# Eight heads a step instead of four in one attention, with 32-row score products in four banks

**Profiler page.** One profiled execution on the slowest core, in us unless ns is written; L12 is line 12 of the kernel. 1 busy time (PEld: TensorE's weight loads), 2 busy tenths in 40 slices (PEclk: granted clock), 3 DMA queues, 4 the chain that ended last, 5 costly groups with the idle time before them and its releaser, 6 DMA issues.

```text
span 1251.5 us, 16413 instructions
## 1 busy us (share of the span) xinstructions
PE 899.1 (72%) x5314; PEld 615.3 (49%) x5314; DVE 679.1 (54%) x1762; ACT 382.3 (31%) x931; POOL 322.8 (26%) x375
## 2 busy tenths in 40 slices
PE   5888788869688865877269979799888644236661
PEld 3455454546576654775246546455445322125551
DVE  1454188732366654534346857668696787662222
ACT  1222122213011111221046766657566333111110
POOL 2100000000121110540542424405422122126773
PEclk8887699969788895898599989989899556557886
DMA  5000500000000004596400000000000910113446
GB/s 204 1 0 0 149 11 0 0 10 1 1 1 0 0 10 150 185 297 196 158 1 2 10 0 0 8 0 2 7 1 2 389 61 1 68 37 67 77 76 134
DMA packets 30562, 72.48 MB, mean 58 GB/s; under 512 B 6792, under 2 KB 17737, under 8 KB 28878
## 3 DMA queue, kind: packets, MB, share of 16 engines
q1 hardware_dynamic: 22062, 56.61, 12.9%
q0 software_dynamic: 8448, 15.21, 6.3%
HBM read 57.63 MB, written 14.17 MB: 57 GB/s over the span
## 4 chain that ended last, share of the span: by engine, by line
issue 34%; PE 26%; DVE 17%; POOL 13%; DMA 5%; ACT 3%; SPq 1%; POOLq 0%; DVEq 0%; ACTq 0%
PE psum L1245 3%; PE psum L1742 3%; POOL scratch L1667 3%; POOL attn_region L1646 2%; PE psum L1716 2%; DMA ffn_region<-in_f_experts_dram 2%; PE psum L880 1%; DVE attn_region L1941 1%; POOL scratch L2628 1%; POOL l_sums L2636 1%; POOL scratch L822 1%; POOL scratch L1354 1%; PE psum L1770 1%; POOL attn_region L1653 1%; PE psum L1254 1%
## 5 line engine op out<-in xcount | busy, mean ns | idle before, releaser
L1861 ACT ACTIVATE attn_region<-attn_region 128x256 f32<-128x256 f32 x256 | 126.8, 497 | 39.7 <-DVE attn_region L1946 38.7
L1941 DVE CUSTOM_DVE_ANT_0 attn_region<-psum,attn_region 128x256 f32<-128x256 f32 x256 | 93.2, 420 | 32.7 <-PE psum L1742 31.0
L1742 PE MATMUL psum<-attn_region 64*128 64x512 f32 (+1 forms) x320 | 106.9, 659 | 2.6 <-POOL attn_region L1646 1.6
L199 POOL TENSOR_TENSOR ln_rstd<-ln_mv,minus_half 128x2 f32<-128x2 f32 x20 | 13.9, 697 | 344.3 <-DVE ln_mv L183 334.2
L1295 DVE SCALAR_TENSOR_TENSOR scratch<-scratch,psum 128x256 f32<-128x256 f32 x36 | 15.2, 421 | 131.9 <-ACT scratch L1282 131.9
L1750 PEld LDWEIGHTS psum<-ident,attn_region 128*128 128x128 f32 x320 | 35.1, 142 | 61.5 <-issue 44.6
L1871 ACT ACTIVATE scratch<-psum 128x512 f32<-128x512 f32 x80 | 46.6, 583 | 47.7 <-PE psum L1750 47.7
L574 PE MATMUL psum<-ffn_region,xT 128*128 128x512 f32 x128 | 60.5, 620 | 0.7 <-ACT xT L214 0.7
L1754 PE MATMUL psum<-ident,attn_region 128*128 128x128 f32 x320 | 49.2, 277 | 13.2 <-DVE scratch L1957 13.0
L2636 POOL DMA_INDIRECT l_sums<-ffn_region,scratch x32 | 50.6, 1582 | 28.0 <-DVE ffn_region L2761 21.1
L1667 POOL TENSOR_TENSOR scratch<-attn_region 128x512 f32<-128x512 f32 x16 | 20.4, 1277 | 131.5 <-ACT attn_region L1865 131.0
(11 more groups left out here) (386 smaller groups left out, 2077.5 us busy)
## 6 DMA issues: line engine op xcount, KB each, us to landing
ffn_region<-in_f_experts_dram SPq DMA_DIRECT2D x33, 384.0 KB, 5.1
attn_region<-in_f_experts_dram SPq DMA_DIRECT2D x4, 3072.0 KB, 20.1
l_expert_rows<-prob SPq DMA_DIRECT2D x16, 256.0 KB, 4.6
ffn_region<-in_f_w_dram SPq DMA_DIRECT2D x1, 2048.0 KB, 11.9
attn_region<-in_l_wo_dram SPq DMA_DIRECT2D x1, 2048.0 KB, 15.1
l_rows<-scratch SPq DMA_DIRECT2D x2, 1024.0 KB, 5.0
attn_region<-in_l_w_dram SPq DMA_DIRECT2D x1, 1536.0 KB, 6.9
ffn_region<-in_f_gate_dram SPq DMA_DIRECT2D x1, 1408.0 KB, 5.8
```

What stands on the lines that cost most here:

```text
L1742: ins = pe.matmul(l2_sc[u % 2][:, n * BANK:(n + 1) * BANK], l2_qT[rows, c, j * P:(j + 1) * P], keys, start=True, stop=True)
L1861: ins = act.activation(l2_prob[:, u % LAG, g * S:(g + 1) * S], l2_prob[:, u % LAG, g * S:(g + 1) * S], ACT.Exp, bias=l2_neg[:, u % LAG, g: ...
L1941: st.mark(dve.tensor_tensor_reduce(out=l2_prob[:, u % LAG, g * S:(g + 1) * S], in0=l2_sc[u % 2][:, g * S:(g + 1) * S], in1=l2_mask[:, j, : ...
```

**Old kernel.**

| what | value |
|---|---|
| median of 3 runs | 1252.15 us (1246.05 to 1259.24) |
| the profiled execution | 1253.42 us, span 1251.5 us |
| busy over the span | TensorE 899.1 us (72%), VectorE 679.1 (54%), ScalarE 382.3 (31%), GpSimd 322.8 (26%) |
| third attention, from its first score product to its end | 643 to about 971 us |
| its four batches | 643 to 725, 725 to 808, 808 to 892, 892 to 971 us |
| second batch, 83 us | TensorE busy 72.91 us, VectorE 57.21, ScalarE 53.16, GpSimd 30.24, granted TensorE clock 0.97 |
| one of the four q and k projections of a batch (eight instructions) | 1.92 us on the chain |

**Task.**

```python
def _L2_xattn_ref(hidden_states, attention_mask, adapter, Wq, Wk, Wv, Wo, gate):
    ...
    bsz, q_len, hid = hidden_states.shape
    n_heads = gate.shape[1]
    head_dim = hid // n_heads
    inv_sqrt_d = 1.0 / math.sqrt(head_dim)

    def split_heads(x, length):
        return x.reshape(bsz, length, n_heads, head_dim).transpose(0, 2, 1, 3)
    q = split_heads(hidden_states @ Wq, q_len)
    k = split_heads(hidden_states @ Wk, q_len)
    v = split_heads(hidden_states @ Wv, q_len)
    cos, sin = _rope_tables(q_len, head_dim, q.dtype)
    q = q * cos + _rotate_half(q) * sin
    k = k * cos + _rotate_half(k) * sin
    scores = jnp.einsum('bhqd,bhkd->bhqk', q, k) * inv_sqrt_d
    scores = scores + attention_mask
    scores = jnp.maximum(scores, jnp.finfo(scores.dtype).min)
    w = jax.nn.softmax(scores.astype(jnp.float32), axis=-1).astype(q.dtype)
    attn_output = jnp.einsum('bhqk,bhkd->bhqd', w, v)
    adapter_len = adapter.shape[1]
    a_k = split_heads(adapter @ Wk, adapter_len)
    a_v = split_heads(adapter @ Wv, adapter_len)
    a_scores = jnp.einsum('bhqd,bhkd->bhqk', q, a_k) * inv_sqrt_d
    a_scores = jnp.tanh(gate) * jax.nn.softmax(a_scores.astype(jnp.float32), axis=-1).astype(q.dtype)
    attn_output = attn_output + jnp.einsum('bhqk,bhkd->bhqd', a_scores, a_v)
    attn_output = attn_output.transpose(0, 2, 1, 3).reshape(bsz, q_len, hid)
    return attn_output @ Wo
```

**Modification.** A step now holds eight heads of 256 keys (2,048 score columns in four banks, made by four products of 32 rows, one per group of 32 channel rows), or all 32 heads of 64 context keys, so a tile has five steps. The scores have one set of four banks; probabilities, queries, mask and wide values have two buffers. Turning, evacuating and weighing go by quarters of a step: ScalarE evacuates the quarters 0 and 2, VectorE 1 and 3, and each quarter is weighed into one 32-row group of the output. ScalarE runs both halves of the next step's exponentials before it evacuates quarter 2. The hardware loop is unrolled; the last sums and the result of a batch are done within the first steps of the next; diagonal keys have half the size; the steps that quantise the next layer's weights are spread over the batches. Most removed lines stand in the listing above and are left out here.

```diff
-        QC = P // (HQ * HD2)
-        NQ = H2 // HQ
+        NQ = P // (HQ * HD2)
         W = HQ * HD2
-        SELF = C * HQ
-        CROSS = C
-        TU = SELF + CROSS
+        SELF, TU = C * 2, C * 2 + 1
         BU = TB * TU
-        LAG = 4
...
-        l2_kdiag = attn_region.take([P, C, HQ, 2, S])
-        l2_akdiag = attn_region.take([P, C, H2 // C, SK])
-        l2_vwide = attn_region.take([P, W + TB * H2 * W])
-        l2_mask = attn_region.take([P, TB, S])
-        l2_qT = attn_region.take([P, C, S])
+        l2_kdiag = attn_region.take([P, C, HQ, S])
+        l2_akdiag = attn_region.take([P, C, HQ, SK])
+        l2_vwide = attn_region.take([P, 2, VW])
+        l2_mask = attn_region.take([P, 2, TB, S])
+        l2_qT = attn_region.take([P, 2, C, S])
-        l2_prob = attn_region.take([P, LAG, 1024])
-        l2_probT = scratch.take([P, 2, 8, P])
+        l2_prob = attn_region.take([P, 2, NQ, BANK])
+        l2_probT = scratch.take([P, NQ, BANK // P, P])
...
-        l2_sc = [bank(1, 2), bank(3, 2)]
+        l2_sc = [bank(1 + g) for g in range(NQ)]
         l2_pt_ps = [bank(5), bank(6)]
         l2_o_ps = bank(7).rearrange("p (a c q) -> p a c q", a=2, c=C)
         l2_repT_ps = bank(0)
         l2_y_ps = bank(0)[:, 0:D]
...
+        SCORE0, SHIFT0, EXP0, TURN0, PV0, O0, Y0 = 2 * NT + 1, 2 * NT + 1, 2 * NT, 2 * NT + 1, NT + 1, NT + 1, 2 * NT
...
+            def scores(u):
+                b, j, k = u // BU, u % BU // TU, u % TU
+                if u:
+                    pe.wait_ge(s_shift, SHIFT0 + 2 * u)
+                if u % BU == 0:
+                    pe.wait_ge(s_l2_rot, 2 * b + 3)
+                if j == 0:
+                    pe.wait_ge(s_l2_diag, 6 * b + (k + 1 if k < SELF else 6))
+                for g in range(NQ):
+                    rows = slice(W * g, W * g + W)
+                    if k < SELF:
+                        c, half = k // 2, k % 2
+                        ins = pe.matmul(l2_sc[g], l2_qT[rows, b % 2, c, j * P:(j + 1) * P],
+                                        l2_kdiag[rows, c, 2 * half:2 * half + 2, :].rearrange("p a k -> p (a k)"), start=True, stop=True)
+                    else:
+                        for c in range(C):
+                            ins = pe.matmul(l2_sc[g][:, c * HQ * SK:(c + 1) * HQ * SK], l2_qT[rows, b % 2, c, j * P:(j + 1) * P],
+                                            l2_akdiag[rows, c, :, :].rearrange("p h k -> p (h k)"), start=True, stop=True)
+                ins.then_inc(s_score, 1)
+            def turn_probs(u, g):
+                n = NQ * u + g
+                pe.wait_ge(s_exp, EXP0 + 2 * u + g // 2 + 1)
+                if n >= 2:
+                    if n % 2 == 0:
+                        pe.wait_ge(s_pt, TURN0 + n // 2)
+                    else:
+                        pe.wait_ge(s_pt_b, n // 2)
+                for t in range(BANK // P):
+                    ins = pe.transpose(l2_pt_ps[n % 2][:, t * P:(t + 1) * P], l2_prob[:, u % 2, g, t * P:(t + 1) * P], ident[:, :])
+                ins.then_inc((s_ptT, s_ptT_b)[n % 2], 1)
+            def weigh(n):
+                if n < 0:
+                    return
+                u, g = n // NQ, n % NQ
+                b, j, k = u // BU, u % BU // TU, u % TU
+                if n % 2 == 0:
+                    pe.wait_ge(s_pt, TURN0 + n // 2 + 1)
+                else:
+                    pe.wait_ge(s_pt_b, n // 2 + 1)
+                if k == 0 and g == 0:
+                    pe.wait_ge(s_l2_v_out, b + 1)
+                    pe.wait_ge(s_o, O0 + TB * b + j)
+                rows = slice(W * g, W * g + W)
+                for a in range(2):
+                    for e in range(2):
+                        turned = l2_probT[:, n % NQ, 2 * a + e, :]
                         if k < SELF:
...
+                            c, h = k // 2, 2 * (k % 2) + a
+                            at = W * (1 + e * H2 + 16 * c + HQ * g + h) - HD2 * h
+                            ins = pe.matmul(l2_o_ps[rows, 0, c, :], l2_vwide[:, b % 2, at:at + W], turned,
+                                            start=(h == 0 and e == 0), stop=(h == HQ - 1 and e == 1))
                         else:
...
+                            at = W * (1 + 8 * a + 2 * g + e) - 2 * HD2 * e
+                            ins = pe.matmul(l2_o_ps[rows, 1, a, :], l2_avwide[:, b % 2, at:at + W], turned,
+                                            start=(e == 0), stop=(e == 1))
+                ins.then_inc(s_pv, 1)
...
+            scores(0)
+            for u in range(B * BU):
+                b, v = u // BU, u % BU
+                if u + 1 < B * BU:
+                    scores(u + 1)
+                for g in range(NQ):
+                    turn_probs(u, g)
+                    weigh(NQ * u + g - 2)
+                if b and v == 0:
+                    turn_sums(b - 1, 1)
+                if b and v == 1:
+                    result(b - 1, 1)
+                if b + 1 < B:
+                    if v == 2:
+                        turn(b + 1)
+                    if v in (3, 4):
+                        project(b + 1, 2 * (v - 3))
+                        project(b + 1, 2 * (v - 3) + 1)
+                    if v == 5:
+                        project_values(b + 1)
+                if v == 6:
+                    turn_sums(b, 0)
+                if v == 7:
+                    result(b, 0)
+                if b == 0 and v == 8:
+                    pe.wait_ge(s_res, 4 * NT + 2)
+                    f2_weights_tensor(pe, bank(0)[:, 0:2])
+            for n in (NQ * B * BU - 2, NQ * B * BU - 1):
+                weigh(n)
+            turn_sums(B - 1, 1)
+            result(B - 1, 1)
...
+            def exps(u, r):
+                j, k = u % BU // TU, u % TU
+                act.wait_ge(s_shift, SHIFT0 + 2 * u + r + 1)
+                if k < SELF:
+                    for n in range(4 * r, 4 * r + 4):
+                        g, a = n // 2, n % 2
+                        h = 16 * (k // 2) + HQ * g + 2 * (k % 2) + a
+                        ps = l2_prob[:, u % 2, g, a * S:(a + 1) * S]
+                        ins = act.activation(ps, ps, ACT.Exp, bias=l2_neg[:, u % 2, n:n + 1], accum_out=l2_sum[:, j, h:h + 1])
+                else:
+                    ps = l2_prob[:, u % 2, 2 * r:2 * r + 2, :]
+                    ins = act.activation(ps, ps, ACT.Exp)
+                ins.then_inc(s_exp, 1)
+            def evac(n):
+                act.wait_ge(s_ptT, TURN0 + n // 2 + 1)
+                if n >= NQ:
+                    act.wait_ge(s_pv, PV0 + n - NQ + 1)
+                act.activation(flat(l2_probT[:, n % NQ, :, :]), l2_pt_ps[0], ACT.Copy).then_inc(s_pt, 1)
+            def products_out(b, j):
+                act.wait_ge(s_pv, PV0 + NQ * TU * (TB * b + j + 1))
+                if b or j:
+                    act.wait_ge(s_oT, TB * b + j)
+                act.activation(l2_raw.rearrange("p a c q -> p (a c q)"), bank(7), ACT.Copy).then_inc(s_o, 1)
             turn_evac(act, turns, xT)
             f2_weights_scalar(act)
             values_out(0)
...
+            for r in range(2):
+                exps(0, r)
+            for u in range(B * BU):
+                b, v = u // BU, u % BU
+                evac(NQ * u)
+                if b and v == 0:
+                    products_out(b - 1, 1)
+                if v == TU:
+                    products_out(b, 0)
+                if u + 1 < B * BU:
+                    exps(u + 1, 0)
+                if u + 1 < B * BU:
+                    exps(u + 1, 1)
+                evac(NQ * u + 2)
+                if b + 1 < B:
+                    if v == 2:
+                        turn_evac(act, turns, xT)
+                    if v == 5:
+                        values_out(b + 1)
+            products_out(B - 1, 1)
...
+            def shift(u, r):
+                b, j, k = u // BU, u % BU // TU, u % TU
+                if u % BU == 0 and r == 0:
+                    dve.wait_ge(s_mask_ok, b + 1)
+                if r == 0:
+                    dve.wait_ge(s_score, SCORE0 + u + 1)
+                    if u >= 2:
+                        dve.wait_ge(s_ptT, TURN0 + 2 * u - 2)
+                        dve.wait_ge(s_ptT_b, 2 * u - 2)
+                    if u >= 2 and (u - 2) % TU == SELF:
+                        dve.wait_ge(s_csum, 2 * ((u - 2) // TU + 1))
+                if k < SELF:
+                    settle(dve)
+                    for n in range(4 * r, 4 * r + 4):
+                        g, a = n // 2, n % 2
+                        st.mark(dve.tensor_tensor_reduce(out=l2_prob[:, u % 2, g, a * S:(a + 1) * S],
+                                                         in0=l2_sc[g][:, a * S:(a + 1) * S], in1=l2_mask[:, b % 2, j, :],
+                                                         scale=1.0, scalar=float(np.finfo(np.float32).min),
+                                                         op0=ALU.add, op1=ALU.max, accum_out=l2_max[:, u % 2, n:n + 1]))
+                    st.wait()
```

(173 more changed lines are left out.)

256 lines of the change are left out of this document (51 added, 205 removed).

**Outcome.** Run time went up by 3.0%.

The changed kernel takes 1292.18 us (1280.84 to 1299.33), the kernel before, measured beside it, 1254.74 us. The ratio is 1.030 with a 95% interval of 1.020 to 1.040: slower by about 37 us, the side that was forecast, but more than the 10 us of the forecast and outside its range.

What follows compares the result with a forecast made beforehand. It took a VectorE and ScalarE ring of 7.2 us a step as the bound: ten steps 72 us, batches 84 (three) and 75 (last), plus 11 for filling and tail, 338 against 328 us, hence 1262 us, between 1236 and 1286.

Steps and rivals of the forecast that it cites:

- the side that was forecast: Whole kernel: slower by over 1%, chance 0.43; third attention 338 us against 328, 10 us longer.
- The weighing of a quarter: Third attention, TensorE: a quarter's eight products share one group, about 0.85 us; 3.4 instead of 1.14 us per eight heads.
- the ring: Third attention, each step: turning, weighing, hand-overs, VectorE's copy and shift, ScalarE's exponentials and copy, about 7.2 us.
- The scores of eight heads: Third attention, TensorE: eight heads' scores take little over one 1.06 us product instead of two.
- TensorE's own sum: Third attention, each step: TensorE's work of 1.2 + 2.0 + 3.4 = 6.6 us, just under the 7.2.
- Everything beside the ten steps: Each third-attention batch: two steps with projection pairs add about 4.3 us each, values and normalisation some 3.
- The edges of the batches: Third attention: most of the edge waits, about 14 us a batch, for GpSimd's sums and key diagonals, go.
- On the other side: Strongest counter-case, weighing: same-group products still overlap as across groups, ring 6.6 us, total about 1239 us; no separate chance.
- the rival: Turning, evacuating and shifting with one score-bank set bound the step; spreading groups leaves about 1290 us; no chance given.

**Why the prediction was wrong in size.**

**The main cause, shown.** The change weighs the values one quarter of a step at a time, and all eight matmul instructions of a quarter write to the same 32 output partitions, so they use the same 32-column group of the array, and the times say that they run one after another. They take 0.99 us; in the kernel before, sixteen such instructions went to the four groups in turn and took 0.57 us. That is 168.4 instead of 52.3 us of TensorE in the stage, 116 us more, on the engine that sets the pace. With only the output groups of the self steps spread again, the changed kernel fell from 1292.2 to 1253.7 us (from 1.030 to 1.004 of the kernel before). With the one-group writing put into the self steps of the kernel before, that went from 1250.4 to 1310.6 us. Both of these variants let each product start its own sum and so leave out the right output; a third, which keeps sums and output and only lets two groups alternate, fell to 1235.4 us, so it is not the summing that costs. Nor does it seem to be that the products of a quarter write the same place: in the context steps they write two places within their group, and a quarter takes 0.99 us all the same.

**What came back, and how much.** Four score products of 32 rows run together: 1.07 us for eight heads instead of 2.12, and over the stage 46.7 instead of 106.9 us, 60 us back. The smaller groups take 8.5 us less, in part by the clock: the granted clock of the stage rose from 0.95 to 0.98 and 1.00. So +116 for weighing, -60 for the scores, +4 for turning, -8.5 for the rest and +5.5 for less overlap between the groups are 57 us more of TensorE, and 22 us less of waits leave the stage's 34.7 us.

**What the 22 us of waits are is not shown.** The change gave queries and mask second buffers and folded the last sums into the next batch, but no run takes these out. Much of the fall needs no such cause: in the kernel before, the one-group writing alone cut TensorE's idle time in the stage from 43.5 to 27.4 us. And with the cheap weighing put into the changed kernel the idle time is back, 56.4 us with the groups spread and 52.4 with the paired quarters, of which 23.9 and 21.0 are waits for ScalarE's copies out of the turning bank.

**Step by step.** The forecast was 1262 us, 10 us more than before; the change cost 37 us. Each step of the forecast is put in short.

- "The weighing of a quarter will take 0.85 us, because its products share a column group." The mechanism was right, the size small: 0.99 us, 0.124 us an instruction against the 0.11 taken from turning. Over 40 steps the four quarters cost 22 us more of TensorE than forecast; the forecast's sum did not feel it, since it took the ring for the limit.
- "The scores of eight heads will take little over one product." Right: 1.07 us (1.2 was put into TensorE's sum).
- "The step is set by a ring through VectorE and ScalarE of 7.2 us, TensorE's own sum of 6.6 lies under it." Wrong on which binds, and low on the sum. The step is 7.39 us of TensorE without a gap. The forecast 6.6 became 1.07 + 4 x 0.59 + 4 x 0.99: turning is 0.59 us a quarter when it alternates with weighing (0.5 was taken), weighing 0.99 (0.85 was taken). That 7.2 came so close to 7.39 is luck. Moving ScalarE's evacuation ahead of its exponentials, which shortens the ring, took the kernel to 1285.8 us, which the intervals cannot tell from 1292.2, and took under 4 us from the stage. Forty steps of 0.19 us are 8 of the 25 us by which the stage missed its forecast (363 measured, 338 forecast).
- "Everything beside the ten steps adds about 12 us a batch." This is the term that failed most. It added 20 us in the first batch and 18 in each of the next two (93.9, 92.1 and 92.0 less ten steps of 7.39). In the second: 9.5 for the two steps with projections, 2.1 for the values, 0.9 for the turning of the input (12.5 together, as forecast), and 5.6 for turning the sums, for the result products and for their waits on VectorE. The forecast put these last at nothing, without saying why. Over three batches the term is 20 us short; the last batch, with filling and tail, came out 3 us under its forecast, and with the 8 us of the longer step that makes the 25 us. The change cost 37 us where 10 were forecast; what is left of these 27 us, some 2, lies outside the stage.
- Would those 5.6 us have been hidden if the ring had been the limit? The runs don't bear it out. With the groups spread, where TensorE waits for 56 us of the stage, the two steps that hold the last sums and the result of the batch before take 9.0 to 10.1 us, about what they take in the changed kernel (9.3 to 9.5).
- "The edges of the batches will mostly vanish." The idle time of TensorE in the stage went from 43.5 to 21.1 us, but at least a part of that is only the longer weighing (see above). And there was less to win than the 14 us a batch of the forecast: in the second batch of the kernel before TensorE is idle for 10.1 of 83 us.
- "On the other side: products in one group overlap anyway, 1239 us." Excluded by the 0.99 us, and by the two runs that change the groups of the self steps.

**The part of the rival that holds.** The ring exists and stands just below: with the groups spread, steps with nothing but scores, turning and weighing take 6.55 to 7.42 us where they took 7.39 to 7.74, and don't shrink by the whole 2.5 us that the weighing saves (4 x 0.63). With two quarters turned back to back and then weighed together, half the concurrency is had (1.00 us for sixteen instructions) at the full output, and the kernel takes 1235.4 us, 0.986 of the kernel before (0.979 to 0.994). So everything else in the change, taken together, was worth having, and the order of the value products was what made it a loss. What the larger step, the buffers and the 32-row scores are worth each was not measured, save for the 60 us of score products.

The Trainium skill, "TensorE: Matmul & The Clock Gate", in its part on packing small matmuls, says that products whose outputs lie in distinct 32-partition slices run concurrently, with 2.38 times for three of them and 3.07 times for four row groups. The traces agree that such products overlap, for other shapes: eight weighing instructions take 0.99 us in one column group and 0.36 in four, and sixteen take 1.86 us in one, 1.00 in two and 0.57 in four, so four groups give 2.8 to 3.3 times. Four 32-row products of 512 columns take 1.07 us where two of 128 rows take 1.72, so four row groups give about 3.2 times, an estimate that halves the 1.72. No run here uses three groups.

**What to carry to other kernels.**

When narrow matmuls are regrouped, write down for each run of neighbours which row group and which output group every one uses; the same products in another order cost about three times as much here. Read it in busy time over the whole group of instructions, not in the mean of one. Settle which engine binds the step: two sums within a tenth of each other (6.6 and 7.2 us here) do not settle it. List every small piece at the edges of a batch with a price: the ones left out here came to 5.6 us a batch. And do not book a fall in an engine's idle time as a gain when the same change gave that engine more work.

**What the runs showed that was not expected.**

- A weighing instruction of 128 moving columns and 32 stationary ones costs 0.124 us in sequence (0.99 / 8; 1.86 / 16 = 0.116 in the longer row), more than the 0.11 us of a 128 x 128 turning instruction (0.44 / 4).
- Four turning instructions behind weighing or behind 32- or 64-row score products show 0.59 us, behind other turning instructions or behind 128-row score products 0.44. With two quarters turned in a row, eight take 1.02 us, where twice 0.59 would be 1.18.
